# Storing and loading attention operands by channel half in an eight-core hybrid kernel

## What was changed

The tiles of k, q, relh and relw become one tile a channel half, laid out so that the first half's eight tiles lie below word 20480 of the arena and the second half's above. Projections run q, k, rh, rw of half 0, then of half 1, then v. Stores and slot 0's loads go by half; slot 0 takes 20 loads in the place of 10. The one-hot rows are first put into a tile `spread`, whose rows lie 7 partitions apart as in the slot, and are copied from there. GpSimd's subtraction for the low part of q goes in four pieces of 512 columns, its additions of taps in pieces of 256.

```diff
-        k_t, k_top, q_t, q_top, relh, relh_top, relw, relw_top = (
-            view((i + 1) * W, CH, [KC, TOK]) for i in range(8))
-        q_low1 = view(9 * W, CH, [TOK])
+            [view(W * (1 + 4 * kc) + at[kc] * TOK, CH, [TOK]) for kc in range(KC)]
+            for at in ((0, 0), (1, 1), (2, 3), (3, 2), (4, 4), (5, 5), (6, 6), (7, 7)))
+        q_low = view(9 * W, CH, [TOK])
+        spread = view(AR - S, KR, [S])
...
-        units = [(what, kc, n) for what in "kq" for kc in range(KC) for n in range(NBLK)]
-        Q_DONE = len(units)
-        units += [(what, kc, n) for kc in range(KC) for what in ("rh", "rw") for n in range(4)]
+        units = [(what, kc, n) for kc in range(KC) for what in ("q", "k", "rh", "rw") for n in range(NBLK)]
+        REL_FROM = [units.index(("rh", kc, 0)) for kc in range(KC)]
...
                 for j in range(4):
                     sp.dma_start(part_rows(k_slot[i], 3 + j),
-                                 (onehot_w if j % 2 else onehot_h)[:, :]
-                                 .unsqueeze(1).to_broadcast([IMG, NH, S])).then_inc(oh_loaded[i], 16)
+                                 spread[3 + j:KR:7, :].unsqueeze(1).to_broadcast([IMG, NH, S])).then_inc(oh_loaded[i], 16)
...
+            sp.wait_ge(v_padded, 16 * 2)
+            for j in range(4):
+                sp.dma_start(spread[3 + j:KR:7, :], (onehot_w if j % 2 else onehot_h)[:, :]).then_inc(spread_ready, 16)
...
+            def load_half(slot, kc, names, first=0):
+                heads = slice(kc * HC, (kc + 1) * HC)
+                for j, name in enumerate(names):
+                    src = rel_rows(name)[kc] if "rel" in name else scr[name][kc * CH:(kc + 1) * CH, :].rearrange("(n d) s -> d n s", d=D)
+                    sp.dma_start(part_rows(slot, first + j)[:, heads, :], src[:, :, 0:S]).then_inc(att.loaded[0], 16)
...
+            store_q_top(0, a_stored)
+            store_keys(0, k_stored)
+            store_q_low(0, q_low_stored)
+            store_rel(0, "relh", a_stored)
+            store_rel(0, "relw", a_stored)
+            sp.wait_ge(k_stored, 16 * 2)
+            sp.wait_ge(a_stored, 16 * 5)
+            sp.wait_ge(spread_ready, 16 * 4)
             load_constants(0)
+            load_half(k_slot[0], 0, K_PARTS)
+            store_q_top(1, b_stored)
+            sp.wait_ge(q_low_stored, 16)
+            load_half(q_slot[0], 0, Q_PARTS)
+            load_half(q_slot[0], 0, REL_PARTS, 3)
+            store_q_low(1, b_stored)
+            store_keys(1, b_stored)
             load_constants(1)
+            store_rel(1, "relh", first_stored, FIRST)
+            sp.wait_ge(b_stored, 16 * 4)
+            load_half(k_slot[0], 1, K_PARTS)
+            load_half(q_slot[0], 1, Q_PARTS)
+            store_rel(1, "relw", first_stored, FIRST)
             load_keys(1)
+            load_parts(1, q_slot[1], Q_PARTS, att.loaded[1])
+            sp.wait_ge(first_stored, 16 * 4)
+            load_half(q_slot[0], 1, REL_PARTS, 3)
+            load_biases(1)
             load_constants(2)
             load_keys(2)
-            sp.wait_ge(att.max_loaded[1], 16)
             load_queries(2)
+            store_rel(1, "relh", rest_stored, REST)
+            store_rel(1, "relw", rest_stored, REST)
+            sp.wait_ge(rest_stored, 16 * 4)
...
+            pool.wait_ge(q_split, 1)
+            for n in range(NBLK):
+                cols = slice(n * BLK, (n + 1) * BLK)
+                last = pool.tensor_tensor(q_low[:, cols], q_t[0][:, cols], q_top[0][:, cols], ALU.subtract)
+            last.then_inc(q_low_ready, 1)
...
-                pool.tensor_tensor(taps[:, :, 0:half, :], taps[:, :, 0:half, :], taps[:, :, half:, :], ALU.add).then_inc(sp_depth, 1)
+                for kc in range(KC):
+                    for n in range(half):
+                        pool.tensor_tensor(taps[:, kc, n, :], taps[:, kc, n, :], taps[:, kc, half + n, :], ALU.add).then_inc(sp_depth, 1)
```

More of the change, by code:

```diff
@@ L289, in conv_attn_hybrid_kernel @@
         proj_mm, proj_act, proj_dve = map(sem, ("proj_mm", "proj_act", "proj_dve"))
-        k_stored, first_stored, early_stored, late_stored, rest_stored, last_stored = map(
-            sem, ("k_stored", "first_stored", "early_stored", "late_stored", "rest_stored", "last_stored"))
+        k_stored, q_low_stored, a_stored, b_stored, first_stored, rest_stored = map(
+            sem, ("k_stored", "q_low_stored", "a_stored", "b_stored", "first_stored", "rest_stored"))
         k_split, q_split, q_low_ready, relh_split, relw_split = map(
@@ L301, in conv_attn_hybrid_kernel @@
         rel_ready = sem("rel_ready")
-        v_padded, sp_summed, sp_first = map(sem, ("v_padded", "sp_summed", "sp_first"))
+        v_padded, sp_summed, sp_first, spread_ready = map(sem, ("v_padded", "sp_summed", "sp_first", "spread_ready"))
         v_stored = [sem(f"v_stored{i}") for i in range(2)]
@@ L337, in conv_attn_hybrid_kernel @@
         NORM_AT, TAPS_AT, POINT_AT = 42, 45, 64
-        TAP_ADDS = 3
+        TAP_ADDS = KC * SPREAD // 2 + 2 * KC
         LAST_STEP = NB * NH + TAIL
@@ L510, in rel_views @@
             if what == "rh":
-                dst = relh[:, kc, :].rearrange("p (b h w) -> p b h w", h=IMG, w=IMG)[:, :, 4 * n:4 * n + 4, :]
+                dst = relh[kc].rearrange("p (b h w) -> p b h w", h=IMG, w=IMG)[:, :, 4 * n:4 * n + 4, :]
                 return dst, ps[0:CH, bank, :].rearrange("p (j b w) -> p b j w", j=4, w=IMG)
-            dst = relw[:, kc, :].rearrange("p (y w) -> p y w", w=IMG)[:, :, 4 * n:4 * n + 4]
+            dst = relw[kc].rearrange("p (y w) -> p y w", w=IMG)[:, :, 4 * n:4 * n + 4]
             return dst, ps[0:CH, bank, :].rearrange("p (j y) -> p y j", j=4)
@@ L529, in _, with rel_rows @@
                 sp.dma_start(v_rows.rearrange("(b r) c -> b (r c)", r=SP_)[:, row * C:(row + PAD) * C], zeros).then_inc(v_padded, 16)
+            def rel_rows(name):
+                return scr[name].rearrange("(d k n) s -> k d n s", d=D, k=KC)
             def store(name, tile, kc, done, cols=slice(0, TOK)):
[L533 to L537, removed]
+                dst = rel_rows(name)[kc] if "rel" in name else scr[name][kc * CH:(kc + 1) * CH, :]
+                sp.dma_start(dst[..., cols], tile[:, cols]).then_inc(done, 16)
             FIRST, REST = slice(0, 3 * S), slice(3 * S, TOK)
@@ L564, in _, with load_biases @@
             Q_PARTS, K_PARTS = ("q_top", "q_low", "q_top"), ("k_top", "k_top", "k_low")
-            def load_biases(b, of="rel"):
+            def load_biases(b):
                 for j, name in enumerate(("relh_top", "relw_top", "relh_low", "relw_low")):
-                    if of in name:
-                        sp.dma_start(part_rows(q_slot[b % 3], 3 + j),
-                                     scr[name][:, b * S:(b + 1) * S].rearrange("(d n) s -> d n s", d=D)).then_inc(att.loaded[b % 3], 16)
+                    sp.dma_start(part_rows(q_slot[b % 3], 3 + j),
+                                 scr[name][:, b * S:(b + 1) * S].rearrange("(d n) s -> d n s", d=D)).then_inc(att.loaded[b % 3], 16)
             def load_keys(b):
@@ L580, in load_queries, with store_keys, store_q_top, store_q_low @@
                 load_biases(b)
-            for kc in range(KC):
+            sp.wait_ge(v_padded, 16 * 2)
+            for j in range(4):
+                sp.dma_start(spread[3 + j:KR:7, :], (onehot_w if j % 2 else onehot_h)[:, :]).then_inc(spread_ready, 16)
+            def store_keys(kc, done):
                 for n, (name, tile) in enumerate((("k_top", k_top), ("k_low", k_t))):
                     sp.wait_ge(k_split, 2 * kc + n + 1)
-                    store(name, tile, kc, k_stored)
-            for kc in range(KC):
+                    store(name, tile[kc], kc, done)
+            def store_q_top(kc, done):
                 sp.wait_ge(q_split, kc + 1)
-                store("q_top", q_top, kc, first_stored)
-            def store_rel(kc, which, cols, done=early_stored):
+                store("q_top", q_top[kc], kc, done)
+            def store_q_low(kc, done):
+                sp.wait_ge(q_low_ready, kc + 1)
+                store("q_low", q_low, kc, done)
+            def store_rel(kc, which, done, cols=slice(0, TOK)):
                 top, low, split = (relh_top, relh, relh_split) if which == "relh" else (relw_top, relw, relw_split)
@@ L595, in store_rel @@
                     sp.wait_ge(split, 2 * kc + n + 1)
[L596 to L608, removed]
@@ L609, in _ @@
-            load_constants(0)
[L610 to L620, removed]
-            load_constants(1)
-            load_keys(1)
@@ L623, in _ @@
[L623 to L629, removed]
+                    store(f"{which}_{part}", tile[kc], kc, done, cols)
+            def load_half(slot, kc, names, first=0):
[3 more added lines that the diff above has]
+                    sp.dma_start(part_rows(slot, first + j)[:, heads, :], src[:, :, 0:S]).then_inc(att.loaded[0], 16)
@@ new lines, in _ @@
```

(78 more changed lines are left out.)

## The computation

```python
# x: (8, 16, 16, 192); 12 heads of 16 channels; S = 256 positions an image
qkv = x.reshape(B, S, C) @ w_qkv + b_qkv
attn  = einsum('bnsd,bntd->bnst', q * scale, k)
rel_h = einsum('bnhwc,hkc->bnhwk', r_q, Rh)      # 16 values a position and head
rel_w = einsum('bnhwc,wkc->bnhwk', r_q, Rw)      # 16 values a position and head
attn  = softmax(attn + rel_h[..., :, None] + rel_w[..., None, :])
out   = einsum('bnst,bntd->bnsd', attn, v) @ w_proj + b_proj
# third block: a depthwise convolution with 9 taps over the positions of an image
```

## The kernel as it stood

| what | before |
|---|---|
| median of 3 runs | 609.16 us |
| the profiled execution: its time, its span | 602.88 us, 601.1 us |
| spans of the cores | 592.7 to 601.1 us |
| mean granted TensorE clock of the cores | 0.789 to 0.802 |
| busy share: PE, DVE, ACT, POOL | 71%, 67%, 36%, 24% |
| queue q1: data moved, share of 16 engines' span | 56.64 MB, 35.4% |
| L899, PE idle before it | 27.3 us |

### One profiled run, no edit

One profiled execution on the slowest core, in us unless ns is written; L12 is line 12 of the kernel. 1 busy time (PEld: TensorE's weight loads), 2 busy tenths in 40 slices (PEclk: granted clock), 3 DMA queues, 4 the chain that ended last, 5 costly groups with the idle time before them and its releaser, 6 DMA issues.

```text
span 601.1 us, 7165 instructions; the slowest of 8 cores (592.7 to 601.1 us)
## 1 busy us (share of the span) xinstructions
PE 427.5 (71%) x2449; PEld 309.4 (51%) x2449; DVE 403.1 (67%) x863; ACT 213.8 (36%) x443; POOL 143.4 (24%) x149
## 2 busy tenths in 40 slices
PE   2364979997553789888978758995643825567897
PEld 2321433697342566666766546774522215245797
DVE  3797756482532665778667677797887889774332
ACT  2232512212022444854765510100224980362232
POOL 4300020430000500224224545457610045100100
PEclk9665979978567888978889687997755858577599
DMA  5400005598878654424005541769000007400000
GB/s 118 94 0 2 0 0 172 155 231 206 161 179 194 184 181 113 120 53 116 3 2 145 146 119 35 228 192 262 11 1 1 1 0 211 158 0 1 1 1 14
DMA packets 39003, 57.29 MB, mean 95 GB/s; under 512 B 6466, under 2 KB 34152, under 8 KB 37752
## 3 DMA queue, kind: packets, MB, share of 16 engines
q1 hardware_dynamic: 38536, 56.64, 35.4%
q10 hardware_dynamic: 432, 0.20, 0.1%
HBM read 39.80 MB, written 14.40 MB: 90 GB/s over the span
## 4 chain that ended last, share of the span: by engine, by line
PE 45%; DVE 27%; SPq 9%; issue 7%; DMA 6%; ACT 3%; POOL 2%; ACTq 0%; DVEq 0%; POOLq 0%
PE ps L1085 5%; PE ps L1154 4%; PE ps L929 3%; PE ps L1394 3%; SPq L525 3%; PE ps L1047 3%; PE ps L899 3%; PE ps L1384 3%; PE ps L917 3%; DVE arena L2189 2%; DMA arena<-in_L_ffn_b_dram 2%; SPq L548 2%; DVE nmx L1740 2%; PE ps L1138 2%; DVE arena L2048 2%
## 5 line engine op out<-in xcount | busy, mean ns | idle before, releaser
L1740 DVE TENSOR_REDUCE nmx<-ps 128x2 f32<-128x512 f32 x96 | 64.0, 681 | 70.0 <-PE ps L899 70.0
L1418 ACT ACTIVATE arena<-ps 128x512 f32<-128x512 f32 x96 | 56.0, 588 | 79.4 <-PE ps L917 78.8
L899 PE MATMUL ps<-k_slot,q_slot 112*128 112x256 f32 x192 | 49.5, 354 | 27.3 <-DMA q_slot<-scr_relw_low 18.1
L899 PEld LDWEIGHTS ps<-k_slot,q_slot 112*128 112x128 f32 x192 | 36.3, 232 | 36.6 <-issue 32.1
L917 PE MATMUL ps<-q_slot,k_slot 114*128 114x256 f32 x192 | 47.0, 332 | 4.2 <-DMA q_slot<-nmx_rows 3.5
L917 PEld LDWEIGHTS ps<-q_slot,k_slot 114*128 114x128 f32 x192 | 33.7, 217 | 9.2 <-DMA q_slot<-nmx_rows 3.9
L2048 DVE TENSOR_TENSOR arena<-arena 128x1728 f32<-128x1728 f32 x16 | 32.4, 2033 | 1.0 <-DMA arena<-v_rows 0.9
L810 POOL TENSOR_TENSOR arena<-arena 96x1536 f32<-96x1536 f32 x5 | 17.2, 3433 | 62.3 <-ACT arena L1543 62.3
L1085 PE MATMUL ps<-arena,wqkv 96*96 96x512 f32 x64 | 29.7, 628 | 1.6 <-DVE arena L1836 1.6
L929 PE MATMUL ps<-arena 128*32 128x256 f32 x384 | 30.8, 447 | 0.0
L1543 ACT ACTIVATE arena<-arena,dw_sb 96x256 f32<-96x256 f32 x60 | 26.6, 497 | 0.0
(11 more groups left out here) (331 smaller groups left out, 1025.6 us busy)
## 6 DMA issues: line engine op xcount, KB each, us to landing
arena<-v_rows SPq DMA_DIRECT2D x16, 864.0 KB, 7.5
k_slot<-scr_k_top SPq DMA_DIRECT2D x16, 192.0 KB, 4.2
q_slot<-scr_q_top SPq DMA_DIRECT2D x16, 192.0 KB, 5.0
arena<-in_L_ffn_w_dram SPq DMA_DIRECT2D x1, 2304.0 KB, 9.0
res<-in_x_dram SPq DMA_DIRECT2D x4, 384.0 KB, 6.2
scr_k_top<-arena SPq DMA_DIRECT2D x2, 768.0 KB, 4.3
scr_k_low<-arena SPq DMA_DIRECT2D x2, 768.0 KB, 4.5
scr_q_top<-arena SPq DMA_DIRECT2D x2, 768.0 KB, 4.3
```

The source lines that it names most:

```text
L899: last = nc.tensor.matmul(ps[:, SCORE_BANKS[j % 3], st * S:(st + 1) * S], q[0:-2, st * P:(st + 1) * P], k[0:-2, :], start=True, stop=True)
L1418: nc.scalar.activation(probs[:, i % 8, :], ps[:, 2 + i % 2, :], ACT.Exp).then_inc(a.p_ready, 1)
L1740: vec.tensor_reduce(mine, ps[:, SCORE_BANKS[j % 3], :].rearrange("p (t s) -> p t s", s=S), AX, ALU.max, negate=True).then_inc(a.mx_ready, 1)
```

## Expected

Bound by SyncE's queue and the DMA engines: gains of 3, 8.3 and 7 us at the three gaps, less 4 us at batch 3, net 14 to 15 us, giving 594 us, range 583 to 606 us.

## Measured

The edit saved 2.9% of the run time.

| what | before | changed |
|---|---|---|
| median, same rounds | 607.41 us (603.2 to 616.5, 4 runs) | 589.18 us (584.95 to 590.38, 4 runs) |
| ratio | | 0.9714, 95% interval 0.9673 to 0.9755 |
| the profiled execution: its time, its span | 602.88 us, 601.1 us | 590.38 us, 588.6 us |
| spans of the cores in it | 592.7 to 601.1 us | 570.8 to 588.6 us |
| VectorE busy | 403.1 us | 390.3 us |

The account below looks back on a forecast made before the run.

Parts of the forecast that it names:

- What bounds the kernel there: After the value projections: SyncE's queue and the DMA engines bind, not arithmetic; TensorE stands still three times, 27.3 us in all.
- The halves move stores and loads under the projections, and gain 14 to 15 us: First half finishes about 25 us before the second; its stores and slot 0's constants move under projections, net 14 to 15 us.
- the first wait 3 us shorter: TensorE's 9.78 us wait for slot 0: 3 us gained, since slot 0 still needs the last relw split.
- The second and third waits: TensorE's waits for slots 1 and 2: the second goes (8.3 us), and most of the third (7 us).
- the 4 us that the forecast gave back at batch 3: At batch 3, loads now meet the remaining stores, so 4 us are lost again.
- The rival: Transfers saturate from 116 us on, gaps only move, about 613 us; no chance of its own, slower by over 2% 0.07.
- its 6 us for ten more transfers: Slot 0's ten added transfers take about 0.6 us of SyncE's queue each, 6 us.
- one issue of 2.45 us: One of slot 0's constants, asked for at about 128 us, holds SyncE's queue for 2.45 us.
- nothing from the shorter additions: GpSimd is busy for 24% of the span, so its shorter additions were expected to bring nothing.

## Looking back

### Why the prediction had the right time for the wrong reason

The main cause of the gain is not the order by halves but two smaller parts of the change. One is the template: the tile whose 16 one-hot rows lie 7 partitions apart, from which the constant rows of the slots (the tiles of 112 rows in which a batch's keys and queries are put together) are copied. The other is GpSimd's additions of taps in pieces of 256 columns. The kernel before with these two, and without the halves, takes 582.43 us where before takes 605.12 us and the whole change 592.27 us in the same rounds. The template alone brought 2.3% (592.36 us against 605.34 us), the short additions alone 1.5% (597.61 us against 605.0 us); the halves took back 9.8 us. The forecast was 594 us with a range of 583 to 606 us, from a gain of 14 to 15 us by the halves alone. It holds the measured 589.18 us by luck: two gains of 13 and 7 us that had no term, less a loss of 10 us where a gain stood, came out near it.

- *What bounds the kernel there.* The prediction said SyncE's queue and the DMA engines, and that TensorE stands still for slots 0, 1 and 2 for 27.3 us. That holds: with the template alone, which changes only transfers, batches 0 to 2 start 3.4 to 11.2 us earlier.
- *The halves move stores and loads under the projections, and gain 14 to 15 us.* The transfers did move: from 110 to 126 us the DMA share rose from 0.64 to 0.78. This step failed in its sign. The prediction had the first wait 3 us shorter; it is 17.22 us instead of 9.78 us, and with the halves alone taken out it is 4.95 us. The last part that slot 0 needs is the second half's relw. VectorE has split it by 138.6 to 142.7 us in the traces, with or without the halves. Without them its store is issued at 139 to 141 us; with them at 152 us, since the queue goes in program order and slot 0's first loads, slot 1's constants, a wait for the second half's stores and six more loads stand in front of it. Which of these holds it is not shown: with slot 1's constants issued behind it, that store moved by only 1 us and the kernel gained nothing (594.42 us), as the queue then idled from 142.8 to 146.7 us at the wait for stores to land. The second and third waits are gone, as foreseen, and the 4 us that the forecast gave back at batch 3 are not seen either (14.7 us from batch 2 to batch 3, against 17.9 us before). Yet the start of batch 2 is only 2.6 us earlier than before, and without the halves, in spite of a wait of 5.87 us there, it is 10.8 us earlier. So most of the 13 us by which the halves are late at batch 0 is made up again: by batch 4 they are 3.6 us behind, and 3.6 us at the last reduction. As a mean over cores and runs the span is 5.9 us longer (582.1 us against 576.2 us), and the rest of the 9.8 us is the spread among the cores, 572.1 to 590.3 us with the halves and 575.4 to 582.8 us without. What makes the cores differ so was not tried. Nor were the other things that came with the halves, as GpSimd's subtraction in four pieces, priced by themselves.
- *The rival.* The prediction named a way to lose: stores of the second half queue behind slot 0's loads, the last relw part lands later, and the gaps only move. The relw part did leave and land later, but the gaps did more than move: three that add up to 27.3 us became one of 17.22 us. The rival was priced at a kernel of 613 us, though 609 us and its 6 us for ten more transfers make 615 us; it had no term for the two parts that gained.
- *Constants and template.* The prediction read one issue of 2.45 us as a cost of the queue and gave the copies from a template no term. This term is missing from the sum: 13 us. Copied from the 16-row tiles, slot 0's four one-hot transfers hold the queue for 6.6 us in all, copied from rows 7 partitions apart for 3.96 us. In the 7 us in which slot 2's four are asked for, 138 GB/s move instead of 77 GB/s, at a DMA share of 0.59 instead of 0.70. Each of the three slots has four of these. The Trainium skill, page "SBUF — State Buffer", section "Door 1: The DMA port swizzle", states that partitions 0 to 15 lie behind 4 of SBUF's 16 DMA ports; as an estimate from its table, the template's rows (3 to 108 in steps of 7 for the first of the four) reach 15. The runs agree in direction: the copies go faster from the spread rows. The ports themselves show in no trace here.
- *GpSimd.* The prediction expected nothing from the shorter additions, because GpSimd is busy for 24% of the span. This step failed: it looked at GpSimd's slack and not at who stands still meanwhile. A GpSimd addition of 1,536 columns runs 3.43 us, and VectorE's addition of 8 columns that meets it has a row of 3.31 us and ends with it; with two pieces of 768 columns it takes 1.71 us, with six of 256 columns 0.60 us. The kernel gained 5 us with the first and 7.4 us with the second. VectorE's busy time fell from 403.1 to 390.3 us although its work is the same, and GpSimd's rose from 143.4 to 150.7 us. The Trainium skill, page "SBUF — State Buffer", section "Who interferes with whom", states that a VectorE instruction with two SBUF inputs and a GpSimd instruction that reads SBUF exclude one another for the whole length of whichever came first. The traces agree: the addition ends with the piece that it met, whatever its length.

### What to carry to other kernels

When a change has several parts, price each of them, the small ones too, and ask of an engine with slack whom its long instructions hold up: cutting them short can pay though its own work grows. In a transfer bound stretch, follow the last piece that the next stage needs through the issuing queue; moving other transfers forward can cost time if they then stand in front of it. Look at which partitions a repeated SBUF source lies in: here the same 16 rows were copied faster from partitions 7 apart than from neighbouring ones.

### What the runs showed of the hardware that was not expected

- A VectorE row can show waiting as busy time: 8 columns that take 0.17 us alone have rows of 0.60, 1.71 and 3.31 us beside GpSimd instructions of about 0.7, 1.8 and 3.43 us. This wait ends between two GpSimd instructions, even where they follow one another directly.
- Short pieces do not free every VectorE instruction. The one with a single input just ahead of that addition, which takes 0.17 us alone, has in the changed kernel (core 1) a row of 1.07 us that goes on past the end of one GpSimd piece (253.59 us) and ends with the next (254.29 us). The same is seen on five of the eight cores. In the kernel before, the row at this place is 0.62 us (core 4). Why it does not get in between was not tried.

```profile
252.86 1.42 POOL L842 TENSOR_TENSOR arena<-arena 96x256 f32<-96x256 f32 x2
253.24 1.07 DVE L1777 TENSOR_SCALAR nmx_parts<-nmx 128x8 int32<-128x8 int32 x1
254.35 0.17 DVE L1779 TENSOR_TENSOR nmx_parts<-nmx,nmx_parts 128x8 f32<-128x8 f32 x1
```

- GpSimd's additions of 256, 512 and 1,536 columns took 725, 1,265 and 3,433 ns: 2.1 ns a column and about 0.18 us fixed (from the first and the last), so six short pieces cost 4.17 us where one took 3.43 us (the records of two pieces overlap by about 0.04 us).
- Copies from SBUF to SBUF that read 16 neighbouring partitions cost far more than the queue showed at one of them: the template takes four loads of 16 KB once, and gave 13 us back over 12 copies of 192 KB.
